# A decoder layer: GpSimd applies the first normalisation and adds the value bias, ScalarE copies the values

## The edit

GpSimd applies the first normalisation, tile by tile, with a semaphore count per tile. ScalarE copies the values from their banks with no bias. GpSimd adds the value bias to x once the second normalisation has read x, and VectorE's attention residual waits for it at the first tile of each batch.

```diff
@@ gpsimd
+            def first_norm(t):
+                root(rs0, mv0, QT, s_ve0, s_rs0, t)
+                pool.wait_ge(s_rs0, t + 1)
+                if t:
+                    pool.wait_ge(s_x0T, 2 * t)
+                for q in range(QT):
+                    nc.gpsimd.tensor_scalar(xn0[:, q, :], x[:, t * QT + q, :], mv0[:, q, 0:1], rs0[:, q:q + 1],
+                                            ALU.subtract, ALU.mult).then_inc(s_xn0, 1)
+            def value_bias(t):
+                pool.wait_ge(s_xn1, t + 1)
+                for half in range(2):
+                    nc.gpsimd.tensor_tensor(x[:, bass.ds(t * QT + 2 * half, 2), :],
+                                            bias_v[:, :].unsqueeze(1).to_broadcast([P, 2, D]),
+                                            x[:, bass.ds(t * QT + 2 * half, 2), :], ALU.add).then_inc(s_xb, 1)
             def first_stage(t, more):
                 if more:
-                    root(rs0, mv0, QT, s_ve0, s_rs0, t + 1)
+                    first_norm(t + 1)
...
                 root(rs1, mv1, QT, s_ve1, s_rs1, t)
-
-            root(rs0, mv0, QT, s_ve0, s_rs0, 0)
+                if t:
+                    value_bias(t - 1)
+
+            first_norm(0)
...
             first_stage(B - 1, False)
+            value_bias(B - 1)
@@ scalar
+            def value(t, half):
+                act.wait_ge(s_vp, 2 * t + half + 1)
+                nc.scalar.activation(v[:, bass.ds(t * QT + 2 * half, 2), :],
+                                     bank[2 + half][:, :].rearrange("p (a d) -> p a d", a=2), ACT.Copy).then_inc(s_v, 1)
             def first_stage(t, begun):
...
                 if begun:
                     query_bias(t - 1)
+                if t + 1 < B:
+                    value(t + 1, 0)
+                    value(t + 1, 1)
             key_bias(0)
+            value(0, 0)
+            value(0, 1)
@@ vector
-            norm_apply(batch_tiles(x, 0), batch_tiles(xn0, 0), mv0, rs0, s_rs0, 0, s_xn0)
...
-            def value(t, half):
-                dve.wait_ge(s_vp, 2 * t + half + 1)
-                nc.vector.tensor_tensor(v[:, bass.ds(t * QT + 2 * half, 2), :],
-                                        bank[2 + half][:, :].rearrange("p (a d) -> p a d", a=2),
-                                        over_two(bias_v), ALU.add).then_inc(s_v, 1)
...
                     if more and c == 0:
+                        dve.wait_ge(s_xn0, QT * (t + 1))
                         norm_moments(QT, st0, mv0, s_mv0, s_ve0, t + 1)
...
-                if more:
-                    norm_apply(batch_tiles(x, t + 1), batch_tiles(xn0, 0), mv0, rs0, s_rs0, t + 1, s_xn0)
                 norm_stats(batch_tiles(x, t), st1, s_st1)
                 dve.wait_ge(s_st1, t + 1)
-                if more:
-                    value(t + 1, 0)
                 norm_moments(QT, st1, mv1, s_mv1, s_ve1, t)
-                if more:
-                    value(t + 1, 1)
-
-            value(0, 0)
-            value(0, 1)
...
+                if g % QT == 0:
+                    dve.wait_ge(s_xb, 2 * (g // QT + 1))
@@ tensor
-                pe.wait_ge(s_xn0, t + 1)
+                pe.wait_ge(s_xn0, QT * (t + 1))
```

More of the change, by code:

```diff
@@ L212, in decoder_layer @@
         s_op, s_z, s_th, s_x1 = (sem(n) for n in ("out_product", "z_made", "tanh_made", "x1_made"))
+        s_xb = sem("value_bias_added")
         s_mt = [sem(f"mask_tile_staged{i}") for i in range(2)]
```

## The program it belongs to

```python
u = silu(layernorm(x) @ W_in.T + b_in)              # first normalisation
h = causal_convolution(u, gamma * (1 - gamma) ** t) # along the batch axis: a recurrence over 4 batches
x = x + tanh(h @ W_out.T + b_out)
Q = layernorm(x) @ Wq.T + bq                        # second normalisation
K = ctx @ Wk.T + bk
V = ctx @ Wv.T + bv                                 # the value bias
x = x + softmax(masked(Q @ K.T) / 16) @ V           # rows of the softmax sum to 1
x = x + shared_ffn(layernorm(x)) + top2_of_8_experts(layernorm(x))
```

## The kernel as it stood

| | before |
|---|---|
| median of 3 runs | 478.75 us (478.7 to 483.5) |
| profiled execution: own time, span | 481.08 us, 479.3 us |
| TensorE busy (matmul), mean granted clock | 438.5 us (91%), 0.971 |
| VectorE busy | 216.1 us (45%) |
| ScalarE busy | 155.5 us (32%) |
| GpSimd busy | 130.7 us (27%) |
| chain that ended last | PE 68%, issue 17%, DVE 7%, ACT 3% |

### One profiled run, no edit

The page is one execution under the profiler, slowest core; times in us unless marked ns, Lnnn a source line. Parts: engine busy times, 40 slices in busy tenths (PEclk is TensorE's granted clock), DMA queues, the critical chain, the costliest instruction groups (busy, mean ns, idle before and its releaser), DMA issues.

```text
span 479.3 us, 6470 instructions
## 1 busy us (share of the span) xinstructions
PE 438.5 (91%) x1978; PEld 338.1 (71%) x1979; DVE 216.1 (45%) x519; ACT 155.5 (32%) x294; POOL 130.7 (27%) x125
## 2 busy tenths in 40 slices
PE   4979999899999987999996999999999999999970
PEld 1554665557777776778774888888888888888850
DVE  2644646538766758364463443323323323322320
ACT  1322233356554553234250242222222222222210
POOL 2121211201111100787700133223223223223320
PEclk9997999999999998999997999999999999999995
DMA  7999012000000054314377132333323323333225
GB/s 237 395 314 282 29 65 98 12 11 13 16 12 16 2 174 176 134 67 144 122 230 253 12 52 49 55 48 52 55 46 54 53 46 55 49 50 55 25 31 186
DMA packets 37460, 45.23 MB, mean 94 GB/s; under 512 B 3360, under 2 KB 30752, under 8 KB 37408
## 3 DMA queue, kind: packets, MB, share of 16 engines
q1 hardware_dynamic: 29440, 35.34, 23.0%
q0 software_dynamic: 7152, 9.34, 12.1%
q10 hardware_dynamic: 848, 0.28, 0.4%
HBM read 28.24 MB, written 18.82 MB: 98 GB/s over the span
## 4 chain that ended last, share of the span: by engine, by line
PE 68%; issue 17%; DVE 7%; ACT 3%; DMA 1%; POOL 1%; POOLq 1%; SPq 0%; DVEq 0%
PE bank L928 57%; PE bank L1082 4%; PE bank L1153 4%; PE bank L1132 2%; DMA early<-in_ctxT 1%; DVE ew_rest L864 1%; DVE feat_rest L762 1%; PE bank L935 1%; ACT ew_high L548 1%; DVE work L783 1%; DVE st L618 1%; DVE work L666 1%; ACT L538 1%; POOL rs L380 1%; POOL x L387 1%
## 5 line engine op out<-in xcount | busy, mean ns | idle before, releaser
L420 POOL DMA_INDIRECT sums<-work x39 | 62.0, 1589 | 166.1 <-ACT work L582 163.6
L928 PE MATMUL bank<-ew_down,work 128*128 x312 | 73.8, 379 | 0.9 <-DVE work L902 0.9
L902 DVE COPY work<-bank 128x512 f32<-128x512 f32 x39 | 27.0, 691 | 103.5 <-PE bank L1153 103.5
L928 PE MATMUL bank<-ew_high,row_high 128*128 x156 | 72.5, 465 | 0.4 <-issue 0.4
L928 PEld LDWEIGHTS bank<-ew_down,work 128*128 128x128 f32 x312 | 59.0, 189 | 10.6 <-issue 1.1
L928 PE MATMUL bank<-ew_high,row_rest 128*128 x156 | 62.3, 400 | 0.0
L928 PE MATMUL bank<-ew_rest,row_high 128*128 x156 | 62.1, 398 | 0.0
L582 ACT ACTIVATE work<-bank,work 128x256 f32<-128x256 f32 x39 | 18.5, 474 | 115.8 <-PE bank L928 103.8
L380 POOL TENSOR_TENSOR rs<-mv,minus_half 128x1 f32<-128x1 f32 (+1 forms) x24 | 16.8, 701 | 114.3 <-DVE mv L626 114.3
L411 POOL DMA_INDIRECT slot_in<-rows_all,slot x32 | 39.0, 1218 | 27.1 <-DVE rows_all L848 17.6
L928 PE MATMUL bank<-work,early 128*128 128x512 f32 x64 | 31.9, 646 | 6.2 <-DVE work L666 5.2
(11 more groups left out here) (129 smaller groups left out, 647.5 us busy)
## 6 DMA issues: line engine op xcount, KB each, us to landing
slot_in<-pad_row SPq DMA_DIRECT2D x1, 5031.0 KB, 27.2
work<-slot_in SPq DMA_DIRECT2D x39, 129.0 KB, 2.1
ew_gu<-in_gate_w SPq DMA_DIRECT2D x8, 512.0 KB, 7.2
ew_gu<-in_up_w SPq DMA_DIRECT2D x8, 512.0 KB, 8.9
ew_down<-in_down_w SPq DMA_DIRECT2D x8, 512.0 KB, 6.9
x<-in_x SPq DMA_DIRECT2D x4, 512.0 KB, 8.4
sums<-x SPq DMA_DIRECT2D x4, 512.0 KB, 3.0
ctx_late<-in_ctxT SPq DMA_DIRECT2D x3, 512.0 KB, 8.9
```

What stands on the lines that cost most here:

```text
L420: nc.gpsimd.indirect_dma_start(out=sums, out_offset=bass.IndirectOffsetOnAxis(ap=slot_row[r][:, D:D + 1].bitcast(I32), axis=0), in_=ex_y[: ...
L902: nc.vector.tensor_copy(ex_hidT, bank[5][:, :].rearrange("p (a b) -> p a b", a=IC)).then_inc(s_ehTc, 1)
L928: ins = mm(dst, lhsT, rhs, start=(n == 0), stop=(n == len(pairs) - 1))
```

## Measured

The kernel needs nearly the same time, 0.49% more.

| | before | after |
|---|---|---|
| median (runs) | 480.88 us (20) | 483.01 us (20) |
| lowest to highest | 478.7 to 483.5 us | 480.57 to 487.08 us |
| ratio to before | | 1.0049, 95% interval 1.0028 to 1.0069 |
| profiled execution: own time, span | 481.08, 479.3 us | 485.46, 483.7 us |
| mean granted clock | 0.971 | 0.969 |

The kernel became slower by 0.5%, about 2.4 us, where 5.2 us less had been forecast. VectorE lost 8.4 us of work and GpSimd took on 30.2 us, over three times as much; ScalarE took on 4.4 us. The 20 runs of the kernel before have their median at 480.88 us, 2.1 us over that of the first three (478.75); the comparison goes by these 20.

A forecast was written before the change was run, and what follows sets the result against it. TensorE was taken to bound the first stage, where the change acts. From 478.75 us, 2.4 us for an earlier TensorE start and 2.8 us for the clock gave 473.5 us; predicted 473.6 us, range 471.8 to 477.5.

The forecast's parts named there:

- The gain at the turn from batch 0 to batch 1: First stage, between batches 0 and 1: TensorE starts 2.4 us earlier and its next eight products save 2.8 us.
- a shorter queue of VectorE: Turn to batch 1: without application and value additions on VectorE, TensorE starts about 34.1 instead of 36.54, 2.4 us.
- the other batches gain nothing: First stage, batches other than the turn to batch 1: VectorE's copy already waits for the transposes, so no gain.
- at half of 1.27 us each, an estimate, they just fit: Batch 0, first normalisation: GpSimd's four tiles, at half of 1.27 us each, fit between 13.5 and 16.14.
- the other side that the prediction named: Batch 0: GpSimd tile 1.3 us, transposes 2.5 us late, clock lost, about 479.5 us; slower by over 1% 0.08.
- The value bias falls into GpSimd's idle time: First stage: the value bias, two additions of 1.27 us per batch, falls into time when GpSimd is idle.
- the clock's 2.8 us: Turn to batch 1: with the break about 1.0 us the clock holds; eight products take 3.67, not 6.46 us.

## Review

### Why the prediction was wrong

The forecast was 473.6 us against 478.75, faster; the ratio came out at 1.0049. The main cause is that GpSimd was given work that takes it 3.5 times as long as VectorE (4.84 against 1.38 us for four tiles) where TensorE waits for it, and work whose overlap slows VectorE where TensorE waits for VectorE. Between the profiles of the kernel before and the changed kernel these cost 4.06 and 3.37 us, and the gain was 5.27 us.

- **The gain at the turn from batch 0 to batch 1** was forecast as 2.4 us from a shorter queue of VectorE and 2.8 us from the clock, 5.2 us together. It was right for these two profiles: from the key products of batch 1 to those of batch 2 TensorE needs 16.04 instead of 21.31 us. VectorE no longer applies the normalisation or copies values there, the break before the up-projection is 1.16 us and its eight products take 3.67 us instead of 6.46. That the other batches gain nothing was right too.
- **Batch 0: "at half of 1.27 us each, an estimate, they just fit".** This step failed. The estimate halved the time of GpSimd's addition of 128x512 elements for a scaling of 128x256. One tile took 1.21 us, nearly as long as the addition of twice the size; VectorE's four take 1.38 us together, GpSimd's 4.84. The tiles were ready at 18.3 us and not at 16.1, TensorE stood 2.77 us, and the products after it took 5.30 us. This is the other side that the prediction named, with a tile at 1.3 us; its 479.5 us for that case is 0.7 us more than its own terms give (473.5 + 2.5 + 2.8 = 478.8). The Trainium skill, page "GPSIMD Engine Reference", section "3. Performance versus the Vector engine", gives a best case of about 1.8 cycles per element at 1.2 GHz, from which 256 elements would take an estimated 0.38 us; the trace's 1.21 us is over three times that. The same section advises VectorE for elementwise work, and the trace agrees (1.38 against 4.84 us for the four tiles). With batch 0 given back to VectorE and nothing else, the ratio to the kernel before fell from 1.0049 to 0.9993, 2.7 us.
- **"The value bias falls into GpSimd's idle time."** It did, and was not free: this step left out the other engine. While GpSimd adds, VectorE's four tiles of the last second normalisation take 3.03 us instead of 1.37, and TensorE's wait for them 2.47 us instead of 0.81. With these additions moved behind the normalisation the tiles took 1.37 us again and the ratio fell from 1.0049 to 0.9985, 3.1 us. With two additions of the same size put at that place into the kernel before, writing scratch that nobody reads, the tiles took 3.03 us and the ratio was 1.0063 (1.0037 to 1.0088). So the overlap is shown as the cause, both ways. The Trainium skill, page "SBUF — State Buffer", section "Who interferes with whom", names SBUF ports that VectorE and GpSimd share: the instruction that comes first holds them to its end, and a scaling by VectorE can take them if its operands allow it. The trace agrees as far as it goes: the longest of the four tiles took 1347 ns, somewhat longer than one addition (1.27 us); no run here separates the ports from another shared part.
- **The size of the two losses** varies between executions. The first 24 products took 8.61 us in the profile of the changed kernel and 9.35 to 10.19 us in the others; GpSimd's end in batch 0 does not move with them, so its wait was 2.77 us in one profile and 1.90 us in another. And a break of TensorE near 2.5 us at the entry of the attention was followed by slower products in two profiles of three.
- **The base of the sum.** The forecast took 5.2 us from 478.75 us, the median of three runs, and read the clock's 2.8 us from a profiled execution of 481.08 us at a mean granted clock of 0.971. The 31 runs of the kernel before that were timed with the experiments fall into two groups: ten at a clock of 0.983 or 0.984, with a median of 479.0 us, and 21 at 0.980 or less, with a median of 482.0 us. The profile is like the second group, and 478.75 us, by its time, like the first. Which breaks keep the higher clock in the first group no profile shows. If the one at the turn to batch 1 does, the 2.8 us cannot be gained there; this is not shown.
- **With both losses removed** (batch 0 normalised by VectorE, the value bias of batch 2 added after the last second normalisation) and the rest of the change kept, the kernel took 477.77 us, a ratio of 0.9922 (0.9894 to 0.9951), 3.8 us under the kernel before. The mechanism of the forecast gain is there: from the key products of batch 1 to those of batch 2 it needs 16.05 us. Of the difference to 5.3 us, 0.7 us is seen in that profile's start, and the rest stays open; 477.77 us is 4.2 us under the second group of runs of the kernel before and 1.3 us under the first.

### What to carry to other kernels

Before work is given to an idle engine, take that engine's time for the same form of instruction from a row; a row of another form is no substitute, and the first batch, which has no slack, decides. Then look at what runs beside it: two engines' idle times are not independent, and an addition that nobody waits for cost 3 us because it lay beside VectorE's link in TensorE's chain. Held back until VectorE's link was done, a wait of 1.7 us for GpSimd, it no longer delayed TensorE.

### What the runs showed of the hardware

A scaling with two scalars per partition, 128x256 in float32, takes 1.21 us on GpSimd (16 of them between 1208 and 1231 ns) and 0.35 us in a row of four on VectorE (1.38 us for the four). GpSimd's addition of 128x512 from SBUF takes 1.27 us.

How much the two engines slow each other differs with what VectorE does. Beside GpSimd's additions four scalings from SBUF take 3.03 us instead of 1.37; an addition whose main input comes from PSUM keeps its time. The rows of the changed kernel, GpSimd and VectorE:

```profile
49.30 1.27 POOL L406 TENSOR_TENSOR x<-work,x 128x512 f32<-128x512 f32 x1 [0.20 <-ACT work L496]
...
96.39 2.50 POOL L397 TENSOR_TENSOR x<-bias_v,x 128x512 f32<-128x512 f32 x2 [0.88 <-DVE work L663]
```

```profile
49.59 0.69 DVE L713 TENSOR_TENSOR work<-bank,bias_out 128x512 f32<-128x512 f32 x1 [1.04 <-PE bank L950]
...
97.56 0.69 DVE L688 COPY work<-bank 128x512 f32<-128x512 f32 x1 [1.25 <-PE bank L957]
```

The addition at 49.59, from a bank in PSUM, and the copy at 97.56, also from a bank, lie wholly inside GpSimd's additions and take the 0.69 us that they take elsewhere. It goes the other way as well: GpSimd's root at 42.62, begun beside VectorE's h update of two SBUF inputs, took 1.54 us where the others of the first stage take 1.02 to 1.05. The root at the same place took 1.54 us in all four profiles of kernels with the change. The roots at 26.20 and 62.25 us, which had begun when such an update started, kept 1.04 and 1.02 us.

```profile
42.55 0.75 DVE L703 SCALAR_TENSOR_TENSOR work<-work,decay 128x512 f32<-128x512 f32 x1
```

```profile
42.62 1.54 POOL L381 TENSOR_TENSOR rs<-mv,minus_half 128x4 f32<-128x4 f32 x1 [4.09 <-DVE mv L658]
```

In the first stage and at the entry of the attention, TensorE's breaks of 1.16 us and less, with no longer one just before them, were never followed by slow products, one of 1.90 us wasn't either, those of 2.46 to 2.77 us were in three of four cases (5.19, 5.30 and 5.37 us, and 3.67), and the pair of 0.75 and 2.67 us was in both profiles that have it (6.46 and 6.64 us).
